# Two experts' weights kept on chip, one Newton chain for two layer norms, and shorter score and routing steps

**Trace summary.** How to read it: one execution, slowest core, us unless ns; L and a number is a source line. 1 busy time by engine, 2 the same in 40 slices (tenths; PEclk the granted TensorE clock), 3 DMA queues, 4 the chain that set the end, 5 groups by cost and what they waited for, 6 DMA issues and landing times.

```text
span 1005.3 us, 25659 instructions
## 1 busy us (share of the span) xinstructions
PE 863.0 (86%) x5423; PEld 752.9 (75%) x5424; DVE 594.6 (59%) x2002; ACT 559.2 (56%) x1427; POOL 561.2 (56%) x445
## 2 busy tenths in 40 slices
PE   1568998897998776477999999999999998799994
PEld 0557887786887765366888888888888887688883
DVE  2458888886888765233555555555555553355552
ACT  2568888886888642133555555555555553355552
POOL 2214667675567755433666666566666653546674
PEclk9879999999999987789999999999999998899997
DMA  7844675564665434989666666886666667947773
GB/s 244 289 179 151 251 242 214 202 226 162 238 241 207 174 115 145 259 258 286 104 108 107 105 107 106 167 169 108 107 106 106 104 103 231 246 82 170 110 107 41
DMA packets 90814, 167.77 MB, mean 167 GB/s; under 512 B 11920, under 2 KB 76048, under 8 KB 86672
## 3 DMA queue, kind: packets, MB, share of 16 engines
q0 software_dynamic: 41728, 63.04, 33.6%
q1 hardware_dynamic: 47888, 103.10, 31.8%
q10 hardware_dynamic: 1152, 1.12, 0.5%
HBM read 76.66 MB, written 90.55 MB: 166 GB/s over the span
## 4 chain that ended last, share of the span: by engine, by line
PE 51%; DMA 15%; DVE 12%; ACT 10%; issue 8%; SPq 3%; ACTq 1%; POOLq 0%; POOL 0%; DVEq 0%
PE bank L1195 14%; PE bank L1197 14%; PE bank L1196 13%; DMA ring<-split_w 7%; DMA X<-in_x 5%; PE bank L1249 4%; PE bank L1279 4%; DVE shl L974 2%; ACT ring L627 2%; DVE ring L771 2%; DMA xl<-lists 1%; ACT ring L667 1%; DVE sxl L962 1%; ACT ring L635 1%; ACT L690 1%
## 5 line engine op out<-in xcount | busy, mean ns | idle before, releaser
L567 POOL DMA_INDIRECT out<-ysb,dest x208 | 324.7, 1561 | 244.9 <-ACT ysb L733 141.0
L533 POOL DMA_INDIRECT lists<-ring,pos x192 | 200.6, 1045 | 131.9 <-DVE pos L955 72.7
L1066 DVE TENSOR_TENSOR xTl<-bank,xTh 128x256 fp32r<-128x256 f32 x208 | 88.4, 425 | 186.5 <-ACT xTh L717 172.5
L722 ACT ACTIVATE hTh<-bank 128x256 fp32r<-128x256 f32 x208 | 80.2, 385 | 204.5 <-PE bank L1279 203.7
L1195 PE MATMUL bank<-ring,xTh 128*128 x416 | 185.2, 445 | 1.1 <-issue 0.9
L1196 PE MATMUL bank<-ring,xTh 128*128 x416 | 165.9, 399 | 0.0
L1197 PE MATMUL bank<-ring,xTl 128*128 x416 | 165.8, 398 | 0.0
L1072 DVE TENSOR_TENSOR hTl<-bank,hTh 128x256 fp32r<-128x256 f32 x208 | 88.4, 425 | 79.6 <-ACT hTh L722 78.6
L1195 PE MATMUL bank<-ring,hTh 128*128 x416 | 134.6, 324 | 0.3 <-DVE hTl L1072 0.3
L717 ACT ACTIVATE xTh<-bank 128x256 fp32r<-128x256 f32 x208 | 80.3, 386 | 89.8 <-PE bank L1249 89.8
L1197 PE MATMUL bank<-ring,hTl 128*128 x416 | 117.9, 283 | 0.0
(11 more groups left out here) (152 smaller groups left out, 1752.9 us busy)
## 6 DMA issues: line engine op xcount, KB each, us to landing
xl<-lists SPq DMA_DIRECT2D x208, 136.5 KB, 2.1
split_w<-ring SPq DMA_DIRECT2D x16, 1536.0 KB, 6.1
ring<-split_w SPq DMA_DIRECT2D x16, 1536.0 KB, 7.5
ring<-in_weights SPq DMA_DIRECT2D x17, 768.0 KB
X<-in_x POOLq DMA_DIRECT2D x16, 512.0 KB, 5.7
out<-X SPq DMA_DIRECT2D x16, 512.0 KB, 6.1
out<-ysb,dest POOLq DMA_INDIRECT x208, 3.9
lists<-ring,pos POOLq DMA_INDIRECT x192, 3.8
```

Of the source, the lines that this page charges most:

```text
L533: nc.gpsimd.indirect_dma_start(out=lists, out_offset=bass.IndirectOffsetOnAxis(ap=pos[p][:, i:i + 1], axis=0), in_=x2[p][:, j, :], in_offs ...
L567: nc.gpsimd.indirect_dma_start(out=rows, out_offset=bass.IndirectOffsetOnAxis(ap=dest[u][:, 0:1], axis=0), in_=ysb[u][:], in_offset=None, ...
L722: nc.scalar.activation(hTh[:, u % 2].rearrange("p k t -> p (k t)"), p_hT[u % 2][:, 0:FF], ACT.Copy).then_inc(s_hh, 1)
L1066: nc.vector.tensor_tensor(xTl[:, u % 2].rearrange("p k t -> p (k t)"), p_xT[u % 2][:, 0:D], xTh[:, u % 2].rearrange("p k t -> p (k t)").bi ...
```

**Old kernel.**

- time, median of 3 runs (range): 1008.02 us (1006.56 to 1010.53)
- profiled execution: own time / span: 1007.28 us / 1005.3 us
- busy: TensorE / VectorE / ScalarE / GpSimd: 863.0 / 594.6 / 559.2 / 561.2 us
- chain that ended last, by engine: TensorE 51%, DMA 15%, VectorE 12%, ScalarE 10%, issue 8%
- weight loads `ring<-split_w`: 16 of 1536 KB, 7.5 us median to landing
- mean granted TensorE clock: 0.952 of full speed

**Task.**

```python
def _L0_gnn_ref(X, A, W, a):
    h = X @ W                                   # 256 -> 128
    e = leaky_relu(h @ a[0] + swap(h @ a[1]), 0.2) + NEG * (1 - A)
    alpha = softmax(e)
    return concatenate([alpha @ h, h], axis=-1)

def _L0_ffn_ref(x, ...):
    shared_out = swiglu(xf @ shared_gate_up.T) @ shared_down.T
    affinity = sigmoid(xf @ gate_w.T)
    sel = top_k(affinity + expert_bias, 3)
    gating = sel_aff / (sel_aff.sum() + 1e-9)
    return shared_out + sum over the 3 of gating * swiglu(xf @ expert_gate_up[e].T) @ expert_down[e].T

x = x + _L0_gnn_ref(_layernorm(x), adj, W, a)
x = x + _L0_ffn_ref(_layernorm(x), ...)
```

**Patch.**

- SyncE no longer stores and reloads the weights of experts 0 and 1: they are split last and stay in slots 0 and 1. Weights are loaded three experts ahead, not seven; the split of an expert stands one step later.
- Both layer norms share one chain: guess, three Newton steps and the shift work on eight columns at once, one step ahead of the first norm's use.
- The self score enters as the bias of four activations instead of four matmuls; the slope moves into the VectorE instruction behind it.
- Expert indices are read as integers without a cast; the tags in the rows are advanced in place.
- Half of x is loaded during the steps; the padding, the late shared group and the table rows stand in another order.

```diff
...
+SP_PADS = 10
 EARLY_STORES = GROUPS - 4
 LATE = 1
-LOADED = 2 * (RING - 4)
+KEPT = 2
+PREFETCH = 3
...
+                if isinstance(e, int) and e >= E - KEPT:
+                    return
...
-            for e in range(2):
-                wait(sp, s_w, 16 * e)
-                sp.dma_start(ring[:, e].bitcast(F32), split_w[e]).then_inc(s_w, 16)
+            stages(sp, (2, expert_weights), (-1, store_group))
             sp.wait_ge(s_counted, 1)
-            for e in range(0, E, 2):
+            for e in range(SP_PADS):
                 pad_list(sp, e, s_pad[0])
-            stages(sp, (-1, store_group), groups=late_groups)
-            sp.wait_ge(s_rows, 1)
+            for i in range(2):
+                sp.wait_ge(s_wout[i], 16 * (E - KEPT) // 2)
+            sp.wait_ge(s_w, 16 * KEPT)
             for i in range(X2_BUFS):
                 sp.wait_ge(s_scat[i], 16 * GROUP_SCATTERS * (GROUPS // X2_BUFS))
-            sp.wait_ge(s_pad[0], 16 * (E // 2))
-            sp.wait_ge(s_pad[1], 16 * (E // 2))
-            sp.wait_ge(s_pad_spare, 16)
+            sp.wait_ge(s_pad[0], 16 * SP_PADS)
+            sp.wait_ge(s_pad[1], 16 * (E - SP_PADS))
+            sp.wait_ge(s_rows, 1)
...
+                done = m - PREFETCH if isinstance(m, int) else sp.to_reg(m - PREFETCH)
                 with sp.If(first == 1):
-                    e = sp.value_load(table[0:1, 0, bass.ds(m, 1)], min_val=0, max_val=E - RING)
-                    sp.wait_ge(s_dn, m)
-                    sp.wait_ge(s_w, 16 * (e + RING - 1))
-                    sp.dma_start(ring[:, bass.ds((e + RING - 1) % RING, 1)].squeeze(1).bitcast(F32),
-                                 split_w[bass.ds(e + RING - 1, 1)].squeeze(0)).then_inc(s_w, 16)
+                    e = sp.value_load(table[0:1, 0, bass.ds(m, 1)], min_val=0, max_val=E - 1 - PREFETCH)
+                    if not (isinstance(m, int) and m <= PREFETCH):
+                        sp.wait_ge(s_const, 16 * CONSTS)
+                        sp.wait_ge(s_dn, done)
+                    sp.wait_ge(s_w, 16 * (e + PREFETCH))
+                    sp.dma_start(ring[:, bass.ds((e + PREFETCH) % RING, 1)].squeeze(1).bitcast(F32),
+                                 split_w[bass.ds(e + (PREFETCH - KEPT), 1)].squeeze(0)).then_inc(s_w, 16)
...
             for m in range(AHEAD):
                 load_tile(m, m)
-            sp.wait_ge(s_w, 16 * 2)
-            sp.dma_start(ring[:, 2].bitcast(F32), split_w[2]).then_inc(s_w, 16)
+            stages(sp, (-1, store_group), groups=late_groups)
+            for e in range(KEPT, PREFETCH):
+                sp.dma_start(ring[:, e].bitcast(F32), split_w[e - KEPT]).then_inc(s_w, 16)
             def step_b(j, u, r):
                 if listed(j, AHEAD):
                     load_tile(j + AHEAD, (u + AHEAD) % 8)
-                if isinstance(j, int) and j % 2 == 0 and j < LOADED:
-                    e = 3 + j // 2
-                    sp.wait_ge(s_w, 16 * e)
-                    sp.dma_start(ring[:, e].bitcast(F32), split_w[e]).then_inc(s_w, 16)
-                if listed(j, -LOADED):
-                    next_expert(j - LOADED)
+                if listed(j, 0):
+                    next_expert(j)
...
-            for c in range(2):
-                load_x(c, c, 0)
-            with pool.Fori(1, GROUPS // 2) as i:
-                for p in range(2):
-                    load_x(2 * i + p, p, i)
+            def load_x(c):
+                wait(pool, s_x[c % 4], 16 * (c // 4))
+                pool.dma_start(X1[:, 4 * c:4 * c + 4, :], xg[c]).then_inc(s_x[c % 4], 16)
+            for c in range(GROUPS // 2):
+                load_x(c)
+            def load_more(c, p, r):
+                if isinstance(c, int) and c < GROUPS // 2:
+                    load_x(c + GROUPS // 2)
...
+            stages(pool, (2, add_h), (4, load_more), (0, scatter), by_four=(scatter,))
...
-            def guess(steps, variance, nw, g):
-                act.wait_ge(variance, g + 1)
-                nc.scalar.activation(nw[:, 1], nw[:, 0], ACT.Ln).then_inc(steps[0], 1)
-                act.wait_ge(steps[0], g + 1)
-                nc.scalar.activation(nw[:, 2], nw[:, 1], ACT.Exp, scale=-0.5).then_inc(steps[1], 1)
-            def guess1(g, p, r):
-                guess(s_ex1, s_ln1[2], nw1, g)
-            def guess2(b, p, r):
-                guess(s_ex2, s_x1[4], nw2, b)
+            def guess(t, p, r):
+                act.wait_ge(s_nt[0], t + 1)
+                nc.scalar.activation(nw[:, 1], nw[:, 0], ACT.Ln).then_inc(s_ex[0], 1)
...
             def slope(b, p, r):
                 act.wait_ge(s_nb, b + 1)
-                nc.scalar.activation(att[:].rearrange("p j n -> p (j n)"), p_n[:], ACT.Copy, scale=SLOPE).then_inc(s_slope, 1)
+                for j in range(GS):
+                    last = nc.scalar.activation(att[:, j], p_n[:, j * P:(j + 1) * P], ACT.Identity,
+                                                bias=hsb[:, p, j, O:O + 1])
+                last.then_inc(s_slope, 1)
...
             def norm2(b, p, r):
-                act.wait_ge(s_x1[8], b + 1)
-                wait(act, s_scat[p], 16 * GROUP_SCATTERS * r)
+                wait_alone(act, s_nt[4], later(b, 4) + 0)
...
             stages(act, (0, copy_x2T), (-1, shared_silu), (3, norm1), (0, exp_logits), (2, exp_scores), (3, copy_xnT),
-                   (1, guess2), (3, split_next), (-1, high0), (2, copy_probT), (-1, high1), (4, guess1), (3, copy_h),
-                   (1, norm2), (0, rows_high), (4, split_shared), (3, slope), by_four=(norm2,))
+                   (4, guess), (1, guess_last), (2, split_next), (-1, high0), (2, copy_probT), (-1, high1), (3, copy_h),
+                   (1, norm2), (0, rows_high), (3, split_shared), (3, slope), by_four=(norm2,))
+            stages(act, (-1, shared_silu), (-1, high0), (-1, high1), groups=late_groups)
             act.wait_ge(s_counted, 1)
-            for e in range(1, E, 2):
+            for e in range(SP_PADS, E):
                 pad_list(act, e, s_pad[1])
-            stages(act, (-1, shared_silu), (-1, high0), (-1, high1), groups=late_groups)
...
             def attention0(b, p, r):
                 dve.wait_ge(s_slope, b + 1)
-                nc.vector.tensor_tensor(att[:], att[:], p_n[:].rearrange("p (j n) -> p j n", j=GS),
-                                        ALU.max).then_inc(s_att[0], 1)
+                nc.vector.scalar_tensor_tensor(att[:], att[:], SLOPE, att[:], ALU.mult, ALU.max).then_inc(s_att[0], 1)
...
+            def deviation(t, p, r):
+                b = later(t, -3)
+                if not isinstance(t, int) or t < GROUPS:
+                    dve.wait_ge(s_ln1[1], t + 1)
+                wait(dve, s_x1[3], later(b, 1) + 0)
+                nc.vector.tensor_scalar(nw[:, 0], mv[:, :, :, 1], EPS, None, ALU.add).then_inc(s_nt[0], 1)
+            def newton(k):
+                def part(t, p, r):
                     if k == 0:
-                        dve.wait_ge(s_ex1[1], c + 1)
-                        wait(dve, s_xn1, c - 1)
-                    newton(k, c, s_ln1, 3, nw1, mv[:, :, 0], ln1[:, p, :, 0], ln1[:, p, :, 1])
-                return part
-            def newton2(k):
-                def part(b, p, r):
+                        dve.wait_ge(s_ex[1], t + 1)
+                        wait(dve, s_xn1, min(t - 1, GROUPS) if isinstance(t, int) else t - 1)
+                        wait(dve, s_x2, t - 4)
+                    else:
+                        dve.wait_ge(s_nt[k], t + 1)
...
-            def add_graph4(b, p, r):
-                dve.wait_ge(s_x1[3], b + 1)
-                nc.vector.tensor_scalar(nw2[:, 0], mv2[:, :, 1], EPS, None, ALU.add).then_inc(s_x1[4], 1)
...
-            def route5(a, p, r):
+            def route6(a, p, r):
                 dve.wait_ge(s_rt[4], a + 1)
-                nc.vector.tensor_copy(topf[:], topi[:, :, 0:TOP]).then_inc(s_rt[5], 1)
...
-                nc.vector.tensor_copy(x2[p][:, :, TAG:GATE], tagbase[:].unsqueeze(2))
+                tag = x2[p][:, :, TAG:GATE]
+                nc.vector.tensor_scalar(tag, tag, float(X2_BUFS * GS * P), None, ALU.add)
...
-                nc.vector.tensor_scalar(tagbase[:], tagbase[:], float(GS * P), None, ALU.add)
...
-            stages(dve, (1, add_graph0), (2, attention0), (3, newton1(0)), (3, newton1(1)),
-                   (1, add_graph1), (3, newton1(2)), (3, newton1(3)), (2, attention1), (1, add_graph2), (4, stats1_0),
-                   (1, add_graph3), (-1, gated0), (0, route0), (4, stats1_1), (0, route1), (-1, gated1), (4, stats1_2),
-                   (0, route2), (1, add_graph4), (0, route3), (0, route4), (0, route5), (0, route6), (1, newton2(0)),
-                   (0, route7), (-1, low0), (0, route8), (1, newton2(1)), (0, route9), (1, newton2(2)), (0, route10),
-                   (-1, low1), (3, split_next), (1, newton2(3)), (4, split_shared), (-1, sum0), (0, route11),
```

(146 more changed lines are left out.)

10 lines of the change are left out of this document (removed).

**Estimate beforehand.** In the first stretch it took no engine as saturated, the order of waits setting the period. Over three stretches its terms gave 1008 - 14 - 5 - 9 - 8 + 3 = 975 us, range 956 to 996.

**Outcome.** The kernel now needs 1.5% less time.

The changed kernel takes 994.14 us (median of 4 runs, 991.85 to 996.51) against 1009.27 us in the runs beside it: ratio 0.9849, 95% interval 0.9819 to 0.9879, so 15 us faster. The profiled execution took 992.49 us, its span is 990.4 us for 1005.3 before.

A forecast was written before the change was run, and what follows sets the result against it.

The forecast's parts named there:

- the group ring: First stretch, loop through ScalarE and VectorE: an earlier last Newton step saves 1.2 us per group, 14 us over about 12.
- the list stretch: Third stretch: loading three experts ahead spreads weight loads, 8 us gained, 3 given back where short experts follow one another.
- the start: Beginning of the kernel: half of the loads of x leave the crowded opening, 5 us gained, an estimate.
- Between the stretches: Between first and third stretch: experts 0 and 1 stay on chip, padding starts at once, table rows come earlier; 9 us gained.
- The forecast's own case against itself: Late short experts each wait for their load, five of about 7 us; group period unchanged; 1021 us; slower given 0.06.
- lie off the ring: First stretch: four score matmuls go and four small biased activations replace one; neither was counted as setting the group period.

**Why the prediction was wrong on the size, and where it was right.**

The forecast was 975 us, a gain of 33; the gain measured was 15. The direction held and 994 us lies inside the range of 956 to 996, near its upper end; of the four terms one was right in size, one came out three times as large, and two had the wrong sign. Against the forecast the group ring is short by 15 us and the list stretch by 13.5, and the start is 11 over. That excess was luck: without it the gain would, by the sum, have been 4 us.

- **The group ring (the loop of waits that sets how often a group of four tiles starts): 14 us forecast, 1 us lost. This is the step that failed, and the main cause of the difference.** The ring is measured between the low halves of the shared rows, one VectorE instruction per group: from the first to the last 312.0 us before, 313.0 after. The forecast said that moving the last Newton step of the second norm ahead of the weight split would free 1.2 us per group on VectorE. It did: from the low part of the first gated half to the low half of the shared rows VectorE took 7.31 us before (218.92 to 226.23) and 6.12 after (291.98 to 298.10). But the low half then takes 2.21 us instead of 1.23, and 2.18 or more in 8 of the 16 groups. GpSimd adds h to x1 at the end of its twelve scatters; before, this 1.20 us addition ended at 205.66, just when VectorE's wait for ScalarE ended, and cost nothing. With VectorE a microsecond earlier it fell on the low half and held it. Together the two are a loop: the positions stand behind the low half, the scatters wait for the positions, the addition stands behind the scatters, and the low half is held by the addition, so the period stays at 20.3 us. The kernel before had the same loop, as long to within 0.1 us as the one through ScalarE: first scatter at 208.56, end of the addition at 226.16, low half at 226.23. So of its period of 20.57 us only about 0.2 could go by a shorter wait for ScalarE alone (an estimate from the two periods), not 1.2. That the addition is the cause is shown: given to VectorE behind the weight split, where it takes 0.68 us, it holds nothing, the low half takes 1.22 us in all 16 groups, the period falls to about 19.5 us, the ring takes 302.1 us instead of 313.0 (4.7 us of this in one group, for the most part unexplained), and the kernel 980.93 us (ratio 0.9753 for 0.9849). GpSimd's own work is not the limit: it waits 2.77 us for the positions before the scatters. Moved to the middle of the scatters, the addition held the sum of the scores instead (1.52 us for 0.21), and the ring took 308.4 us; the same move in the kernel before made that 1.4% slower. The forecast had looked for the next wait on VectorE, ScalarE and TensorE, and left out what GpSimd does at that moment.
- The page SBUF — State Buffer of the Trainium skill states, in its section SBUF: two separate sides, that GpSimd and a VectorE instruction with two SBUF inputs (or in a mode that uses two ports) lock the port pair that they share for the whole instruction, and that the one that starts later is blocked, rather than both being slowed. The trace agrees: the low half and the sum of the scores read two SBUF tiles, and were held by 1.0 and 1.3 us, until the 1.20 us addition was over, which itself did not grow. On who starts first the rows differ from it: the low half's record begins 0.09 us after the addition's, but that of the score sum 0.25 us ahead of it, and it was held all the same; here the measured rows decide.
- **The start: 5 us forecast, 16 measured.** Right in sign, for an incomplete reason: the forecast gave the credit to the loads of x, of which half now come later. Putting the split of the expert weights back one step alone brought the first low half from 67.0 to 73.2 us and the time to 1000.27 us; all loads of x first, two in flight, alone moved it only to 68.1 us (992.28 us); both together to 78.5 us (1001.35 us). So 11.5 of the 16 us lie in the split and in the loads that crowd it, the split first. With the split alone put back, ScalarE's first normalization stands behind the first weights (23.53 us for 17.49); with both, it is later loads of weights, of 8.7 to 11.4 us each, that stand in the chain of waits. The other 4.5 us stay open.
- **Between the stretches: 9 us forecast, 8.4 measured** (ahead by 15.0 us at the last low half, by 23.4 at the first tile's result). The reason was half right: the dummy rows that pad the lists have left the chain of waits, but it is not their earlier landing that sets the end now; the last scatter does, issued at 397.37 us and waited for 6.96 us.
- **The list stretch: 8 us gained and 3 given back forecast, 4.7 gained and 11.8 given back.** Both terms were mis-sized. The gain was read from 23.3 us in which TensorE waits for list tiles, but 7.3 of them are the wait for the very first tile, which belongs between the stretches, and 8.5 came late (at 844.80 and 874.14 us); 7.5 us were left that spreading the first loads could save. The forecast also read 7.41 us as the cost of a list tile behind those loads; that is the load's own time, and TensorE waited 1.88 us for that tile. Loading weights three experts ahead spreads the first loads, as forecast, and costs more where short experts, with few tiles each, follow one another. There each expert's load waits in SyncE's queue for the one before, four of them for 6.3 to 7.3 us. TensorE works 30 of 40 us, at a mean granted clock of 0.89: it waits 4.9 us for list tiles, which stand behind the weight loads in the same queue, and 4.6 us because VectorE waits for the weights themselves. The lead over the kernel before falls from 27.2 to 15.4 us between tiles 168 and 192. With seven ahead again that lead only fell from 17.6 to 16.9 us, and the early gain was lost; in time the two are not told apart (ratio 0.9828 against 0.9849, with overlapping intervals). The forecast's own case against itself named this mechanism and put it at 35 us for five loads; it cost a third of that. That list tiles already loaded cover part of each wait is the likely reason, and is only argued. The same case also had the group ring keep its period, as it did.
- **The four small biased activations and the four score matmuls that went lie off the ring: right while the low half was held.** ScalarE, done with those activations, still waited 0.53 us for the low half (300.42). With the addition on VectorE, what follows them on ScalarE starts at 249.52 us, 0.3 us after the low half has ended at 249.21, so there they end last; what that costs was not tried.

The 15 us measured are thus 16 from the start, less 1 in the ring, plus 8 between the stretches, less 8.5 in the list stretch.

**What to carry to other kernels.**

When a wait is taken off a ring, look at what every other engine does in the microsecond into which the work moves, and how long the loop through that engine already is, GpSimd's tensor instructions above all: an overlap that was free while VectorE waited became a hold once it did not, and here it ate the whole gain. A small addition at a place where VectorE waits for TensorE anyway was better done there than on GpSimd (0.68 us against 1.20, and nothing held). In a queue that works in order, a load that waits for the load before it also stops what stands behind it, so a shorter lookahead is to be counted where the pieces of work are short, not on the average.

**What the runs showed of the hardware.**

Where a GpSimd addition of 1.2 us holds the VectorE instruction beside it, it does not slow it in proportion, it holds it until the addition is over: an instruction of 1024 columns grew by 1.0 us, one of 64 columns from 0.21 to 1.52, and one of four columns, 0.22 us in the median of the kernel before, to 1.47. The addition itself stayed at 1.19 to 1.20 us in these. Not every instruction was held: in the changed kernel one that adds a PSUM tile to an SBUF tile (128x512) ran from 146.40 us inside the addition of 145.88 to 147.08 and took its usual 0.69 us, and a reciprocal of four columns at 39.90, inside the addition of 39.76 to 40.94, took 0.18.
